# Expert and shared-FFN weights copied once to bf16 in DRAM, then loaded from there by SyncE

## The edit

Two parts. GpSimd, once it has issued the K/V weight loads (near 155 us in the profile), issues 18 casting copies from DRAM to DRAM: all weights of the shared FFN and the experts, float32 to bf16, into four new DRAM tensors. Later the loads of these weights into SBUF read the bf16 tensors without a cast, and are issued by SyncE instead of GpSimd, after a wait for all 18 copies. The calculation is the same.

```diff
+    if stage == "full":
+        wgus = dram("wgus", [128, 8 * 2048], BF16, kind="ExternalOutput")
+        dws = dram("dws", [128, 8192], BF16, kind="ExternalOutput")
+        w1s = dram("w1s", [8, 128, 8192], BF16, kind="ExternalOutput")
+        w2s = dram("w2s", [8, 128, 8192], BF16, kind="ExternalOutput")
...
     lw_wv = WV.n
+    if stage == "full":
+        p.emit("gpsimd", lambda e: e.dma_start(out=wgus, in_=wguh, max_dma_last_dim=8192), inc=CST, inc_n=16)
+        p.emit("gpsimd", lambda e: e.dma_start(out=dws, in_=dwh, max_dma_last_dim=8192), inc=CST, inc_n=16)
+        for e8 in range(8):
+            p.emit("gpsimd", lambda e, e8=e8: e.dma_start(out=w1s[e8], in_=w1p[e8], max_dma_last_dim=8192), inc=CST, inc_n=16)
+            p.emit("gpsimd", lambda e, e8=e8: e.dma_start(out=w2s[e8], in_=w2p[e8], max_dma_last_dim=8192), inc=CST, inc_n=16)
+        cst_all = CST.n
...
-    p.wait("gpsimd", T, t_attn)
-    p.wait("gpsimd", SC, sc_attn)
+    p.wait("sync", T, t_attn)
+    p.wait("sync", SC, sc_attn)
     for _s in range(3):
-        p.wait("gpsimd", TRDs[_s], trd_all_xfT[_s])
-    p.wait("gpsimd", PTR[0], ptr_last[0])
-    p.wait("gpsimd", PTR[1], ptr_last[1])
+        p.wait("sync", TRDs[_s], trd_all_xfT[_s])
+    p.wait("sync", PTR[0], ptr_last[0])
+    p.wait("sync", PTR[1], ptr_last[1])
+    p.wait("sync", CST, cst_all)
...
-        p.emit("gpsimd", lambda e, fn=fn, li=li: e.dma_start(
-            out=wgu_sb[li][:, 0:1024], in_=wguh[:, fn * 2048:fn * 2048 + 1024],
-            max_dma_last_dim=8192), inc=GU[li], inc_n=16)
+        p.emit("sync", lambda e, fn=fn, li=li: e.dma_start(
+            out=wgu_sb[li][:, 0:1024], in_=wgus[:, fn * 2048:fn * 2048 + 1024]),
+            inc=GU[li], inc_n=16)
...
-            p.wait("gpsimd", T, t_h_free[par])
-            p.emit("gpsimd", lambda e, e_i=e_i, par=par: e.dma_start(
-                out=w1_sb[par][:], in_=w1p[e_i + 2], max_dma_last_dim=8192), inc=W1S[par], inc_n=16)
+            p.wait("sync", T, t_h_free[par])
+            p.emit("sync", lambda e, e_i=e_i, par=par: e.dma_start(
+                out=w1_sb[par][:], in_=w1s[e_i + 2]), inc=W1S[par], inc_n=16)
...
-            p.wait("gpsimd", T, t_ye_last)
-            p.emit("gpsimd", lambda e, e_i=e_i: e.dma_start(
-                out=w2_sb[:], in_=w2p[e_i + 1], max_dma_last_dim=8192), inc=W2S, inc_n=16)
+            p.wait("sync", T, t_ye_last)
+            p.emit("sync", lambda e, e_i=e_i: e.dma_start(
+                out=w2_sb[:], in_=w2s[e_i + 1]), inc=W2S, inc_n=16)
```

More of the change, by code:

```diff
@@ L111, in build_program @@
     GU = [mk("GU0"), mk("GU1")]; GUB = [mk("GU0b"), mk("GU1b")]
-    W1S = [mk("W10"), mk("W11")]; W2S = mk("W2S")
+    W1S = [mk("W10"), mk("W11")]; W2S = mk("W2S"); CST = mk("CST")
     TRDs = [mk(f"TRD{i}") for i in range(3)]
@@ L764, in load_wgu @@
         li = fn % 2
-        p.emit("gpsimd", lambda e, fn=fn, li=li: e.dma_start(
-            out=wgu_sb[li][:, 0:1024], in_=wguh[:, fn * 2048:fn * 2048 + 1024],
-            max_dma_last_dim=8192), inc=GU[li], inc_n=16)
-        p.emit("gpsimd", lambda e, fn=fn, li=li: e.dma_start(
-            out=wgu_sb[li][:, 1024:2048], in_=wguh[:, fn * 2048 + 1024:fn * 2048 + 2048],
-            max_dma_last_dim=8192), inc=GUB[li], inc_n=16)
+        p.emit("sync", lambda e, fn=fn, li=li: e.dma_start(
+            out=wgu_sb[li][:, 0:1024], in_=wgus[:, fn * 2048:fn * 2048 + 1024]),
+            inc=GU[li], inc_n=16)
+        p.emit("sync", lambda e, fn=fn, li=li: e.dma_start(
+            out=wgu_sb[li][:, 1024:2048], in_=wgus[:, fn * 2048 + 1024:fn * 2048 + 2048]),
+            inc=GUB[li], inc_n=16)
         gu_ld[fn] = (GU[li].n, GUB[li].n)
@@ L774, in build_program @@
         load_wgu(f0)
-    p.emit("gpsimd", lambda e: e.dma_start(out=dw_sb[:], in_=dwh, max_dma_last_dim=8192), inc=DW, inc_n=16)
+    p.emit("sync", lambda e: e.dma_start(out=dw_sb[:], in_=dws), inc=DW, inc_n=16)
     dw_ld = DW.n
@@ L779, in build_program @@
     for e0 in range(2):
-        p.emit("gpsimd", lambda e, e0=e0: e.dma_start(
-            out=w1_sb[e0][:], in_=w1p[e0], max_dma_last_dim=8192), inc=W1S[e0], inc_n=16)
+        p.emit("sync", lambda e, e0=e0: e.dma_start(
+            out=w1_sb[e0][:], in_=w1s[e0]), inc=W1S[e0], inc_n=16)
         w1_ld[e0] = W1S[e0].n
-    p.emit("gpsimd", lambda e: e.dma_start(
-        out=w2_sb[:], in_=w2p[0], max_dma_last_dim=8192), inc=W2S, inc_n=16)
+    p.emit("sync", lambda e: e.dma_start(
+        out=w2_sb[:], in_=w2s[0]), inc=W2S, inc_n=16)
     w2_ld[0] = W2S.n
@@ L828, in build_program @@
             fn = fc + 2
-            p.wait("gpsimd", T, t_wgu_free[fn % 2])
+            p.wait("sync", T, t_wgu_free[fn % 2])
             load_wgu(fn)
```

## What the kernel has to compute

```python
# x: (2, 8192, 1024)
x = x + attn(layernorm(x), W, b)            # q,k,v = split(x@W+b); softmax(q k^T/32, causal) @ v
y = layernorm(x)
h      = silu(einsum('nd,edf->nef', y, w1))          # 8 experts, 1024 -> 1024
routed = einsum('ne,ned->nd', combine_top2(softmax(y @ router_w)), einsum('nef,efd->ned', h, w2))
gate, up = split(y @ shared_gate_up)
shared = sigmoid(y @ shared_gate_w) * (silu(gate) * up @ shared_down)
x = x + routed + shared
```

## Where the time went without the edit

| what | value |
|---|---|
| median of 2 runs (lowest, highest) | 2558.4 us (2553.91, 2562.9) |
| the profiled execution | 2551.28 us |
| its span, slowest core (all cores) | 2549.6 us (2535.8 to 2549.6) |
| TensorE matmul busy | 2137.0 us, 84% |
| VectorE, ScalarE, GpSimd busy | 729.1, 706.5, 58.7 us |
| chain that ended last | PE 70%, DMA 8%, ACT 8%, DVE 5% |
| DMA, mean | 149.70 MB, 59 GB/s |
| `w<-w1p`, `w_sb<-w2p` (8 each, 2048 KB), median to landing | 12.9 us each |
| `wgu<-wguh` (16 of 256 KB), median to landing | 4.7 us |

### Its profile

One profiled execution on the slowest core, in us unless ns is written; L12 is line 12 of the kernel. 1 busy time (PEld: TensorE's weight loads), 2 busy tenths in 40 slices (PEclk: granted clock), 3 DMA queues, 4 the chain that ended last, 5 costly groups with the idle time before them and its releaser, 6 DMA issues.

```text
span 2549.5 us, 26306 instructions; the slowest of 8 cores (2535.8 to 2549.6 us)
## 1 busy us (share of the span) xinstructions
PE 2137.0 (84%) x9600; PEld 929.9 (36%) x9600; DVE 729.1 (29%) x945; ACT 706.5 (28%) x1256; POOL 58.7 (2%) x190
## 2 busy tenths in 40 slices
PE   1436999989899897978761665999999999999999
PEld 0112343334333333433320222444444444444444
DVE  3422432442534424243432111303122130211203
ACT  4304323432533425353514222020211202011120
POOL 0000000000000000000000000000000000000000
PEclk8778999999999999989885788999999999999999
DMA  7462321430523414142318110003111112211013
GB/s 157 103 90 74 85 46 34 93 87 4 119 50 65 100 30 97 54 94 69 91 35 145 25 25 9 1 8 59 34 34 33 34 34 54 46 33 34 1 34 132
DMA packets 204062, 149.70 MB, mean 59 GB/s; under 512 B 176160, under 2 KB 176288, under 8 KB 203936
## 3 DMA queue, kind: packets, MB, share of 16 engines
q1 hardware_dynamic: 189872, 101.88, 16.8%
q0 software_dynamic: 14064, 46.16, 10.6%
HBM read 142.79 MB, written 8.39 MB: 59 GB/s over the span
## 4 chain that ended last, share of the span: by engine, by line
PE 70%; DMA 8%; ACT 8%; DVE 5%; SPq 3%; issue 2%; ACTq 2%; DVEq 2%
PE pO L892 17%; PE sp L871 17%; PE pO L536 9%; PE pO L505 9%; DMA xb<-xkv 5%; PE pO L417 4%; PE sp L802 3%; PE sp L807 3%; SPq L226 3%; PE sp L348 3%; DMA xb<-xq 2%; PE pO L263 2%; PE pO L841 2%; ACTq L51 2%; DVEq L51 2%
## 5 line engine op out<-in xcount | busy, mean ns | idle before, releaser
L871 PE MATMUL sp<-Q_sb,w 128*128 128x512 bf16 x2048 | 443.3, 379 | 0.0
L892 PE MATMUL pO<-w_sb,hb 128*128 128x512 bf16 x2048 | 443.3, 379 | 0.0
L901 DVE SCALAR_TENSOR_TENSOR O<-pO,c_sb,O 128x1024 f32<-128x1024 f32 x128 | 164.3, 1284 | 719.7 <-PE pO L892 719.7
L879 ACT ACTIVATE hb<-sp 128x1024 bf16<-128x1024 f32 x128 | 131.1, 1024 | 753.0 <-PE sp L871 753.0
L417 PE MATMUL pO<-V_sb,PTd 128*128 128x512 bf16 x1088 | 263.0, 397 | 68.8 <-DMA PTd<-P 65.2
L348 PE MATMUL sp<-K_sb,Q_sb 128*128 128x512 bf16 x1088 | 255.6, 390 | 51.8 <-ACT P L390 40.6
L871 PEld LDWEIGHTS sp<-Q_sb,w 128*128 128x128 bf16 x2048 | 200.4, 98 | 241.6
L892 PEld LDWEIGHTS pO<-w_sb,hb 128*128 128x128 bf16 x2048 | 200.4, 98 | 241.6
L505 PE MATMUL pO<-xlnT,wkv_sb 128*128 128x512 bf16 x1024 | 227.1, 384 | 58.6 <-DMA xlnT<-xlnb 58.6
L536 PE MATMUL pO<-wkv_sb,xlnT 128*128 128x512 bf16 x1024 | 232.1, 380 | 0.0
L802 PE MATMUL sp<-Q_sb,wgu 128*128 128x512 bf16 x256 | 112.1, 438 | 103.3 <-DVE hb L821 80.0
(11 more groups left out here) (80 smaller groups left out, 1036.9 us busy)
## 6 DMA issues: line engine op xcount, KB each, us to landing
xb<-xkv SPq DMA_DIRECT2D x64, 512.0 KB, 4.6
xb<-xq SPq DMA_DIRECT2D x32, 512.0 KB, 4.3
w<-w1p POOLq DMA_DIRECT2D x8, 2048.0 KB, 12.9
w_sb<-w2p POOLq DMA_DIRECT2D x8, 2048.0 KB, 12.9
out<-O SPq DMA_DIRECT2D x16, 512.0 KB, 2.6
wkv_sb<-wkvh POOLq DMA_DIRECT2D x2, 2048.0 KB, 31.6
wgu<-wguh POOLq DMA_DIRECT2D x16, 256.0 KB, 4.7
wq_sb<-wqh POOLq DMA_DIRECT2D x1, 2048.0 KB, 22.3
```

What stands on the lines that cost most here:

```text
L871: p.emit("tensor", lambda e, e_i=e_i, th=th, fc=fc, dc=dc, nbq=nbq, jj=jj: e.matmul(sp[jj][:, nbq * 512:nbq * 512 + 512], w1_sb[e_i % 2][: ...
L879: p.emit("scalar", lambda e, th=th, fc=fc, jj=jj: e.activation(out=hb[th][:, fc * 1024: fc * 1024 + 1024], in_=sp[jj][:], func=AF.Silu), i ...
L892: p.emit("tensor", lambda e, th=th, tc=tc, fc=fc, nbq=nbq: e.matmul(pO[tc % 2][:, nbq * 512:nbq * 512 + 512], hb[th][:, fc * 1024 + tc * 1 ...
L901: p.emit("vector", lambda e, tl=tl, tc=tc, e_i=e_i: e.scalar_tensor_tensor(out=O[tl][:], in0=pO[tc % 2][:], scalar=c_sb[:, tl * 8 + e_i: t ...
```

## On the chip

The kernel now needs 10.8% more time.

The changed kernel takes 2834.29 us (median of 11 runs, lowest 2829.83) against 2561.19 us for the kernel before, measured beside it. The ratio is 1.1084, 95% interval 1.106 to 1.1108: about 275 us slower. In some runs, here and in the experiments, one die ran at a lower clock and the time was longer: ratios and comparisons leave such runs out, or take cores of the other die where no run is without it.

The account below looks back on a forecast made before the run. Attention, turning around one P buffer, was to be slowed by transposes landing late beside the copies, with no load bounding the changed stages: 2558 + 20 + 146 - 5 = 2719 us, stated as 2710 for overlap, range 2620 to 2840.

Parts of the forecast that it names:

- No load is waited for, so faster loads give at most 5 us: Gate/up and expert stages: no load bounds the kernel, so halved bytes and issue from SyncE give back at most some 5 us.
- The copies cost what casting loads cost, 222 us of all engines, and with 75% of the engines that is a window of 295 us: From attention's opening: about 38 MB of copies at the software queue's earlier price, 222 us; at 75.3% of engines, about 295 us.
- A transpose beside the copies lands in 25.5 us, and a tile waits for one: Attention's tile loop: transposes land in 25.5 us instead of 2.8, so a tile takes some 29 us, a quarter of the speed.
- About 20 us for the late first transposes of the inputs, then 146 us in the loop over tiles: Copy window of 295 us: about 20 to late first transposes, 80 to projections; the remaining 195 lose 146 us.
- The mechanism itself: Attention: copies crowd the DMA engines, transposes land late and tiles slow; chance 0.88 for slower by over 2%.
- The rival of the forecast: Attention: DRAM-to-DRAM copies take few or slow engine slots, transposes land within 7.3 us; 2553 us; chance 0.10 for within 2%.
- The first term: Opening of attention: about 20 us lost to the late first transposes of the inputs.
- the second: Attention's loop over tiles: 146 us lost, from 195 us at a quarter of the work.
- the gain of 5 us: Later weight loads: at most some 5 us given back by halved bytes and issue from SyncE.
- the 9 us that were rounded away: Whole kernel: the sum was 2719 us, stated as 2710 since projections and transposes partly overlap.

## Afterwards

### Why the direction came out as forecast, the size only at the edge of the range, and the path not

The kernel got 275 us slower (2834.29 against 2561.19 us, ratio 1.1084) because the 18 casting copies from DRAM to DRAM fill all 16 DMA engines from the start of attention until about 565 us, and the transposes and input loads that attention lives on have to take turns with them, one packet of theirs to one of the copies (5446 to 5446 from 200 to 400 us). With the copies added alone to the kernel before, the time was 2833 to 2836 us (ratio 1.1077); with the new loads alone it was 2557.75 us (ratio 1.000, interval 0.9983 to 1.0018). The forecast was 2710 us, slower, with a range up to 2840; the measured time lies just inside that range, and this is partly luck: two terms were wrong in opposite directions, as told below.

- "No load is waited for, so faster loads give at most 5 us": right, and nearer to zero. A 2048 KB load fell from 12.9 to between 8 and 10 us, and TensorE's waits in the gate/up stage stayed at 80.0 and 23.3 us.
- "The copies cost what casting loads cost, 222 us of all engines, and with 75% of the engines that is a window of 295 us": the first term that was too small. The volume is 39.85 MB and not 38, and above all the price of a MB was wrong. The whole software queue took 396 us instead of 270 for the same 46.16 MB. With the copies left out its remaining 6.31 MB took 1.9% of 2553.9 us, 49 us. So the 39.85 MB of weights cost 221 us as float32 loads into SBUF and 347 us as copies within DRAM. While they ran the copies had 94.3% of the engines (200 to 400 us) and not 75%; they filled them from about 195 to 565 us, 370 us.
- "A transpose beside the copies lands in 25.5 us, and a tile waits for one": also too small. The 25.5 us were read beside a load of the K/V weights, whose packets carry 2 KB (4.20 MB in 2112) and took 0.26 us each (75.3% of 45 us x 16 engines). The copies' packets carry 4 KB and took about 0.55 us (85.3% of 400 us x 16 engines, over 9921 packets). Transposes landed in a median of 48.8 us, and in 73.8 us while the first inputs were prepared; with the copies moved behind the V projection, P's transposes landed in 81.2 us. There a tile took the turns of two transposes, P's and that of an input of the next block, which the forecast did not count.
- "About 20 us for the late first transposes of the inputs, then 146 us in the loop over tiles": this is the step that failed; the 20 us had no working behind them. The first K projection needs eight input tiles, each loaded, normed and transposed, with three load buffers between. Five of the eight transposes were issued after 190 us, when the copies had the engines, some 40 us apart, and the last landed about 75 us after its issue. The projection's second part began at 429.67 instead of 215.31 us: 214.4 us were lost where 20 were forecast, and the loop over tiles lost only 63.3 us, because by then the copies were nearly through. The first term was 194 us too low and the second 83 us too high; with the gain of 5 us that did not come and the 9 us that were rounded away, that makes the 124 us between 2710 and 2834.
- The mechanism itself stood. Where the copies were made to fall into the loop over tiles, a tile took 83 us instead of 7.3, and the time was 2882.66 us. With w1's copies alone, 42% of the bytes, 138 us were lost. Spread out, one copy to four tiles, they still cost 171 us.

The rival of the forecast, that copies within DRAM leave the engines enough room for a transpose to land within a tile's 7.3 us, is refuted: medians of 73.8 and 81.2 us are ten times that.

Why a transpose suffers so much is shown by the packets. A transpose is some 1049 packets of under 512 bytes (176160 in 168 transposes), 66 on each of 16 engines. From 200 to 400 us the copies' queue and SyncE's queue moved 5446 packets each, so a pair of them took 200 x 16 / 5446 = 0.59 us, and a transpose needs 66 such turns, 39 us, in place of the 2.8 us in which it lands alone. Only six transposes fit between 195 us and the K projection's second part at 429.67 us: SyncE's queue moved 6480 packets there, the copies' queue 6473. A landing of 73.8 us is about twice 39 us, because the transpose before was often still in the queue: one was issued at 191.77 us and landed near 264.8, the next was issued at 230.88. With the copies cut into packets of 510 bytes (0.085 us each, from 95.6% of 400 us x 16 engines over 72381 packets), transposes landed in 15.6 us while all queues together moved no fewer bytes per second (153 against 123 GB/s). The Trainium skill, page "DMA: Bandwidth & Descriptors", section "Queues, rings and completion order", says that each DMA engine goes round its queues and takes a whole packet from one before it turns to the next. The trace agrees, with its 5446 packets of each. By that rule the wait of a transpose goes with the size of the other queue's packets, and the two runs agree in direction: 3.98 KB and 48.8 us against 510 bytes and 15.6 us.

Left open: why a byte copied within DRAM costs more than one loaded into SBUF. It was 8.7 us of all engines for a MB in the burst and (322 - 49) / 39.85 = 6.9 us when the copies were spread, against 5.5 us for loads. All eight cores make the same copies at the same time; no run had a single core make them.

### What to carry to other kernels

Look first whether anybody waits for the transfer that a change makes faster; here nobody did, and the loads alone measured 1.000. Then treat idle DMA share as latency that other queues depend on, not as free room: a background transfer of large packets multiplied the landing time of a chain of small-packet transposes at both places in attention where it was tried, and pacing it (171 us lost instead of 275) only softened that. When pricing such a collision, walk the chain that runs at the moment the traffic starts, transfer by transfer, and price each by its packets: here each took turns with one of the copies', 0.59 us for the pair, so 39 us a transpose. The late transposes at the start cost 214 us, and a forecast that had looked at the steady loop gave them 20.

### What the runs showed of the hardware that was not expected

- Two queues that both had work took turns packet for packet, whatever the size: 5446 packets of about 4 KB and 5446 packets, most of them under 512 bytes, from 200 to 400 us in the changed kernel; 9215 and 9215 from 300 to 640 us with the copies moved behind the V projection.
- Copies from float32 to bf16 within DRAM ran at 21.72 MB in 200 us, 109 GB/s counted at the destination, with the engines 94.3% taken by them. Casting loads into SBUF moved 171 GB/s from 1360 to 1400 us before the change.
- Loads of bf16 without a cast came in at up to 437 GB/s in the changed kernel, some 2.5 times those 171 GB/s; here the bytes are the same at the destination.
- The cut at 1024 gave packets of 510 bytes and the cut at 8192 packets of 3.98 KB. With the small ones GpSimd was held at the issue for 59 to 74 us after every three copies of 2048 KB, and the small updates queued behind it stopped attention for 263 us. With the large ones all 18 copies were issued in 12 us.
- SyncE too is held when its transfers don't drain: an issue of one input transpose took up to 37.4 us in the changed kernel and 1.2 us in a quiet stretch.
